# Deviations by square root and reciprocal, attention weights spread by SyncE, and row operations on VectorE in a graph network kernel

### What does this kernel compute?

```python
def _layernorm(x, axis=-1, eps=1e-05):
    m = jnp.mean(x, axis=axis, keepdims=True)
    v = jnp.var(x, axis=axis, keepdims=True)
    return (x - m) / jnp.sqrt(v + eps)
...
    # attention
    alpha = e / denom[dst]
    agg = jax.ops.segment_sum(h[src] * alpha[:, :, None], dst, num_segments=n)
    out = (agg.reshape(n, HEADS * HEAD_DIM) + gat_bias) @ proj_w.T + proj_b
    out = (out - mu) * jax.lax.rsqrt(var + LN_EPS) * ln_gamma + ln_beta
...
    # gated unit
    hv = (1.0 - z) * n + z * hv
...
    x = _layernorm(x + _L0_gnn_ref(x, ...))   # sage convolutions
    x = _layernorm(x + _L1_gnn_ref(x, ...))   # attention
    x = _layernorm(x + _L2_gnn_ref(x, ...))   # MLP
    x = _layernorm(x + _L3_gnn_ref(x, ...))   # message rounds
```

### Which lines change?

Three stages (`sage_first`, `sage_second`, `attend`) take the deviation as a square root on ScalarE and a reciprocal on VectorE, where a logarithm and an exponential on ScalarE stood. In `attend` the two weight tables are loaded by SyncE in one transfer each per group, where GpSimd issued eight each, and the two additions `extra` and `extra2` move from GpSimd to the end of VectorE's half step. In `last_nodes` the subtraction `diff` moves from GpSimd to VectorE. The same edit of the deviation stands in all three stages; it is shown once.

```diff
 # sage_first (sage_second and attend alike, with two square roots)
-                    act.activation(s.log[h % 2][:, :], s.var[h % 2][:, :], ACT.Ln, bias=g.eps[:, 0:1]).then_inc(s.log_done, 1)
-                    act.wait_ge(s.log_done, h - 1)
-                    act.activation(s.rstd[h % 2][:, :], s.log[h % 2][:, :], ACT.Exp, scale=-0.5).then_inc(s.rstd_done, 1)
+                    act.activation(s.std[h % 2][:, :], s.var[h % 2][:, :], ACT.Sqrt, bias=g.eps[:, 0:1]).then_inc(s.std_done, 1)
...
                 if 1 < h:
+                    dve.wait_ge(dev.std_done, h - 1)
+                    dve.reciprocal(dev.rstd[h % 2][:, :], dev.std[h % 2][:, :]).then_inc(dev.rstd_done, 1)
                     dve.wait_ge(dev.rstd_done, h - 1)
...
 # attend
+        def of_heads(table, k):
+
+            return table[:, slots(k)].unsqueeze(1).broadcast_to([HEADS, HEAD_DIM, GROUP])
...
+                    need(sp, msg_done, k - 2)
+                    sp.dma_start(alpha[k % 3][:, :], of_heads(g.alpha, k)).then_inc(alpha_here[k % 3], 16)
+                    need(sp, self_done, k - 2)
+                    sp.dma_start(own_alpha[k % 3][:, :], of_heads(g.own_alpha, k)).then_inc(own_here[k % 3], 16)
...
-                if (k := at(h, -4)) is not None:
-                    load_weights(k)
-                if (k := at(h, 1)) is not None:
-                    landed(pool, rows_here, k)
-                    need(pool, v2_done, k - 2)
-                    pool.tensor_tensor(extra[k % 3][:, :, :], at_dst[k % 2][:, :, :], per_tile(g.row[:, 3, :]), ALU.add).then_inc(extra_done, 1)
-                if (k := at(h, 4)) is not None:
-                    pool.wait_ge(x2_done, k + 1)
-                    need(pool, v3_done, k - 3)
-                    pool.tensor_tensor(extra2[k % 4][:, :, :], x2[k % 2][:, :, :], per_tile(g.row[:, 4, :]), ALU.add).then_inc(extra2_done, 1)
...
                 if (k := at(h, 1)) is not None:
                     dve.wait_ge(u_summed, k + 1)
                     add_pair(out[k % 2], ps_u, 0).then_inc(out_done, 1)
+                    landed(dve, rows_here, k)
+                    dve.tensor_tensor(extra[k % 3][:, :, :], at_dst[k % 2][:, :, :], per_tile(g.row[:, 3, :]), ALU.add).then_inc(extra_done, 1)
+                if (k := at(h, 4)) is not None:
+                    dve.wait_ge(x2_done, k + 1)
+                    dve.tensor_tensor(extra2[k % 4][:, :, :], x2[k % 2][:, :, :], per_tile(g.row[:, 4, :]), ALU.add).then_inc(extra2_done, 1)
...
 # last_nodes
-                if ok(n := h - 3):
-                    pool.wait_ge(cand_done, n + 1)
-                    need(pool, part_done, n - 2)
-                    pool.tensor_tensor(diff[n % 3][:, :], vT[n % 5][:, :], cand[n % 3][:, :], ALU.subtract).then_inc(diff_done, 1)
...
+                if ok(n := h - 3):
+                    dve.wait_ge(cand_done, n + 1)
+                    need(dve, part_done, n - 2)
+                    dve.tensor_tensor(diff[n % 3][:, :], vT[n % 5][:, :], cand[n % 3][:, :], ALU.subtract).then_inc(diff_done, 1)
```

More of the change, by code:

```diff
@@ L432, in __init__ @@
         self.var = [ph.sb(f"{name}_var{b}", [P, count * QUAD]) for b in range(depth)]
-        self.log = [ph.sb(f"{name}_log{b}", [P, count * QUAD]) for b in range(depth)]
+        self.std = [ph.sb(f"{name}_std{b}", [P, count * QUAD]) for b in range(depth)]
         self.rstd = [ph.sb(f"{name}_rstd{b}", [P, count * QUAD]) for b in range(depth)]
         self.squared = [ph.sem(f"{name}_squared{k}") for k in range(count)]
-        self.var_done, self.log_done, self.rstd_done = (ph.sem(f"{name}_{n}") for n in ("var_done", "log_done", "rstd_done"))
+        self.var_done, self.std_done, self.rstd_done = (ph.sem(f"{name}_{n}") for n in ("var_done", "std_done", "rstd_done"))
     def tiles(self, h, k):
@@ L649, in _ @@
                         dve.wait_ge(dev.squared[2], n + 1)
-                    need(dve, dev.log_done, h - 3)
+                    need(dve, dev.std_done, h - 3)
                     dve.tensor_reduce(dev.var[h % 2][:, :], dev.square[(h - 1) % 2][:, :, :], mybir.AxisListType.X, ALU.add
@@ L808, in _ @@
                     two = 2 * QUAD
[L809 to L812, removed]
+                    act.activation(dev.std[h % 2][:, 0:two], dev.var[h % 2][:, 0:two], ACT.Sqrt, bias=g.eps[:, 0:1]).then_inc(dev.std_done, 1)
+                    act.activation(dev.std[h % 2][:, two:], dev.var[h % 2][:, two:], ACT.Sqrt, bias=g.eps[:, 1:2]).then_inc(dev.std_done, 1)
                 if ok(n := h - 2):
@@ L845, in _ @@
                         dve.wait_ge(dev.squared[2], n + 1)
-                    need(dve, dev.log_done, 2 * (h - 3))
+                    need(dve, dev.std_done, 2 * (h - 3))
                     dve.tensor_reduce(dev.var[h % 2][:, :], dev.square[(h - 1) % 2][:, :, :], mybir.AxisListType.X, ALU.add
@@ L864, in _ @@
                 if 1 < h:
+                    dve.wait_ge(dev.std_done, 2 * (h - 1))
+                    dve.reciprocal(dev.rstd[h % 2][:, :], dev.std[h % 2][:, :]).then_inc(dev.rstd_done, 1)
                     dve.wait_ge(dev.rstd_done, h - 1)
@@ L1226, in _ @@
         def _(pool):
[L1227 to L1236, removed]
-            for h in range(-4, halves):
-                if (k := at(h, -4)) is not None:
-                    load_weights(k)
-                if (k := at(h, 1)) is not None:
-                    landed(pool, rows_here, k)
-                    need(pool, v2_done, k - 2)
-                    pool.tensor_tensor(extra[k % 3][:, :, :], at_dst[k % 2][:, :, :], per_tile(g.row[:, 3, :]), ALU.add).then_inc(extra_done, 1)
-                if (k := at(h, 4)) is not None:
-                    pool.wait_ge(x2_done, k + 1)
-                    need(pool, v3_done, k - 3)
-                    pool.tensor_tensor(extra2[k % 4][:, :, :], x2[k % 2][:, :, :], per_tile(g.row[:, 4, :]), ALU.add).then_inc(extra2_done, 1)
+            for h in range(-4, halves):
                 if (k := at(h, 9)) is not None:
@@ L1299, in _ @@
                     act.wait_ge(dev.var_done, h - 1)
-                    act.activation(dev.log[h % 2][:, 0:QUAD], dev.var[h % 2][:, 0:QUAD], ACT.Ln, bias=g.eps[:, 0:1]).then_inc(dev.log_done, 1)
+                    act.activation(dev.std[h % 2][:, 0:QUAD], dev.var[h % 2][:, 0:QUAD], ACT.Sqrt, bias=g.eps[:, 0:1]).then_inc(dev.std_done, 1)
                     e = h % 2
-                    act.activation(dev.log[h % 2][:, QUAD:], dev.var[h % 2][:, QUAD:], ACT.Ln, bias=g.eps[:, e:e + 1]).then_inc(dev.log_done, 1)
-                    act.wait_ge(dev.log_done, 2 * (h - 1))
-                    act.activation(dev.rstd[h % 2][:, :], dev.log[h % 2][:, :], ACT.Exp, scale=-0.5).then_inc(dev.rstd_done, 1)
+                    act.activation(dev.std[h % 2][:, QUAD:], dev.var[h % 2][:, QUAD:], ACT.Sqrt, bias=g.eps[:, e:e + 1]).then_inc(dev.std_done, 1)
                 if (k := at(h, 6)) is not None:
@@ L1336, in _ @@
                 if (k := at(h, 0)) is not None:
-                    landed(dve, alpha_here, k, 16 * HEADS)
+                    landed(dve, alpha_here, k)
                     dve.wait_ge(a_summed, k + 1)
@@ L1340, in _ @@
                     dve.tensor_tensor(msg[k % 2][:, :], ps_a[:, :], alpha[k % 3][:, :], ALU.mult).then_inc(msg_done, 1)
-                    landed(dve, own_here, k, 16 * HEADS)
+                    landed(dve, own_here, k)
                     dve.wait_ge(b_summed, k + 1)
```

### Where does the old version spend its time?

How to read it: one execution, slowest core, us unless ns; L and a number is a source line. 1 busy time by engine, 2 the same in 40 slices (tenths; PEclk the granted TensorE clock), 3 DMA queues, 4 the chain that set the end, 5 groups by cost and what they waited for, 6 DMA issues and landing times. The chain is left out here.

```text
span 5426.1 us, 63320 instructions
## 1 busy us (share of the span) xinstructions
PE 4390.3 (81%) x17634; PEld 2545.8 (47%) x17634; DVE 3825.6 (71%) x5578; ACT 2973.8 (55%) x4750; POOL 3871.5 (71%) x4105
## 2 busy tenths in 40 slices
PE   7799999677775999716766658886999996999997
PEld 4477777555553444304444434443444443444443
DVE  4588888699997666567777759996555553666665
ACT  3488888799997555407666665553222221222222
POOL 2577777488885777528999945556777775777775
PEclk9899999899998999858888879998999997999998
DMA  8677676466653777624444414443333332333331
GB/s 285 231 218 221 218 221 223 154 170 176 176 174 119 225 230 229 177 73 136 132 129 135 128 60 158 162 159 118 101 104 97 103 100 62 99 87 91 92 92 55
DMA packets 558903, 803.23 MB, mean 148 GB/s; under 512 B 97357, under 2 KB 253632, under 8 KB 558558
## 3 DMA queue, kind: packets, MB, share of 16 engines
q1 hardware_dynamic: 433415, 576.58, 33.7%
q0 software_dynamic: 121760, 219.33, 14.2%
q10 hardware_dynamic: 3383, 3.27, 0.2%
HBM read 513.56 MB, written 298.95 MB: 150 GB/s over the span
## 5 line engine op out<-in xcount | busy, mean ns | idle before, releaser
L127 POOL DMA_INDIRECT round_at_src<-x,of_src_s x392 | 398.1, 1016 | 119.5 <-issue 119.2
L127 POOL DMA_INDIRECT round_at_dst<-x,of_dst_s x392 | 383.7, 979 | 123.9 <-issue 118.5
L1258 PE MATMUL attend_ps_w<-w_W_uv,attend_hid 128*128 128x256 f32 x392 | 173.7, 620 | 226.2 <-ACT attend_hid L1308 226.2
L1689 ACT ACTIVATE round_hid<-round_ps_hid,cols_s 128x512 f32<-128x512 f32 x196 | 134.1, 684 | 312.8 <-PE round_ps_hid L1642 310.5
L135 POOL DMA_INDIRECT h<-first_rows,of_goal_s x196 | 226.2, 1154 | 87.3 <-issue 58.8
L1447 POOL TENSOR_TENSOR nodes_rstd<-nodes_shifted,nodes_minus_half 128x4 f32<-128x4 f32 x98 | 135.2, 1380 | 206.3 <-DVE nodes_shifted L1515 206.3
L135 POOL DMA_INDIRECT out<-round_res,of_goal_s x196 | 235.2, 1200 | 54.5 <-issue 53.3
L1231 POOL DMA_DIRECT2D attend_alpha<-alpha x392 | 192.0, 519 | 114.7 <-POOLq L37 114.7
L127 POOL DMA_INDIRECT second_at_src<-h,of_src_s x196 | 211.3, 1078 | 87.6 <-issue 51.1
L135 POOL DMA_INDIRECT x<-attend_rows,of_goal_s x196 | 205.2, 1047 | 95.4 <-issue 52.2
L1745 DVE TENSOR_TENSOR_SCAN round_total<-round_keep,round_total,round_hid 128x512 f32<-128x512 f32 x192 | 241.8, 1276 | 40.1 <-ACT round_hid L1689 32.7
(11 more groups left out here) (380 smaller groups left out, 14556.0 us busy)
## 6 DMA issues: line engine op xcount, KB each, us to landing
x<-first_x SPq DMA_DIRECT2D x196, 256.0 KB
hidden_xT<-in_xT SPq DMA_DIRECT2D x98, 256.0 KB, 4.3
h<-hidden_h POOLq DMA_DIRECT2D x98, 256.0 KB, 4.7
first_xT<-in_xT SPq DMA_DIRECT2D x98, 256.0 KB, 3.0
second_x<-x SPq DMA_DIRECT2D x98, 256.0 KB, 4.0
x<-second_x SPq DMA_DIRECT2D x98, 256.0 KB
scores_x_in<-x SPq DMA_DIRECT2D x98, 256.0 KB
x<-scores_x SPq DMA_DIRECT2D x98, 256.0 KB, 4.2
```

The lines of the kernel that those rows point to most:

```text
L127: pool.indirect_dma_start(out=rows[:, u, :], out_offset=None, in_=table, in_offset=bass.IndirectOffsetOnAxis(ap=index[:, QUAD * n + u:QUAD ...
L1258: last = pe.matmul(psum[:, j, :, :], columns[:, j * P:(j + 1) * P], weights[:, :, :], start=True, stop=True)
L1689: act.activation(hid[k % 2][m][:, :], ps_hid[m][:, :], ACT.Relu, bias=g.col[:, c:c + 1]).then_inc(hid_done, 1)
```

### What were the times without the change?

| what | value |
|---|---|
| time, median of 3 runs | 5424.83 us (5415.62 to 5429.21) |
| profiled execution: time, span | 5428.1 us, 5426.1 us |
| busy: TensorE, VectorE, ScalarE, GpSimd | 4390.3, 3825.6, 2973.8, 3871.5 us |
| `sage_first`, about | 135 to 960 us |
| `sage_second`, about | 960 to 1720 us |
| `attend`, about | 2410 to 3200 us |
| `last_nodes`, about | 3225 to 3720 us |
| both `edge_round`, about | 3730 to 5426 us |
| `attend`, weight transfers issued on GpSimd | 392 of 519 ns (`alpha`), 392 of 507 ns (`own_alpha`) |
| `attend`, additions on GpSimd | 49 of 1314 ns (`extra`), 49 of 1318 ns (`extra2`) |
| `attend`, VectorE and ScalarE busy | 568.84 and 534.01 of 790 us |

### What happened to the run time?

Faster: a run takes 3.7% less time than it did.

The kernel takes 5222.67 us (5220.35 to 5224.82) where the one before takes 5423.61 us: ratio 0.963, with an interval of 0.9614 to 0.9647, so 201 us less. The prediction had forecast 61 us less, 5364 us, with 5300 as the lowest time it allowed.

The account below looks back on a forecast made before the run. GpSimd was taken to bound three of the four changed stages, with VectorE next in the attention and full in the last node stage. 16 + 105 - 60 = 61 us off gave 5364 us, range 5300 to 5415.

Parts of the forecast that it names:

- The step that failed: Last node stage: VectorE, busy 347 of 350 us, takes 98 subtractions of 0.68 us, adding 67; counted as 60 us lost.
- the sum: Whole kernel: 16 us off the first two stages, 105 off the attention, 60 lost in the last node stage: 61 off.
- The term that was mis-sized: Attention: VectorE bounds next, 569 us busy plus 67 additions and 16 reciprocals, 652; about 685 with waits, 105 off.
- The square root: Three stages: one table per stage, dropping two 1.28 us loads per half step, some 270 us of ScalarE in each.
- The first two stages: Both sage stages: dropped loads uncover a full GpSimd, whose indirect transfers stay; 8 us off each.
- The rival named for the other side: Attention's VectorE-ScalarE chain sets its pace: saves 40 us, first two stages nothing, node stage pays 67; 5452 us; slower 0.10.

### Why was the prediction wrong?

**The main cause.** The attention gained 138 of the 201 us. GpSimd had set its pace: sixteen issues, two additions and four scatters filled every group of about 15 us. With the issues and additions moved, VectorE sets it at 12.65 us a group. Neither half of the change gives this alone. With only the deviation changed in the old kernel, 48 groups took 720 us (730 before, 607 with the full change); with the full change but logarithm and exponential kept in the attention they took 679 us, since VectorE then waited 0.9 us a half step for the exponential behind the table loads, and the kernel took 88 us more. So the two halves gain 10 and 51 us alone and 123 together. Of the work on GpSimd the additions weigh more than the issues: with only the additions put back the kernel took 70 us more, because they made VectorE stand, and with only the issues put back 20 us, which is close to the noise.

**The step that failed.** The prediction charged the last node stage 60 us, because VectorE was busy 347 of 350 us there and would get 98 subtractions of 0.68 us more. The stage gained 33 us, so this step is 93 of the 140 us by which the sum fell short. Busy was not work: in nearly every half step one scaling (`res`, a value times its reciprocal deviation) took 1.75 us, where an equal operation takes 0.68, because it started while GpSimd's subtraction ran and stood still until that ended. On VectorE the subtraction costs about 0.60 us from start to start and frees 1.06 us; the half step fell from 4.91 to 4.56 us, where a loop between TensorE and ScalarE seems to bound it. The run that shows it left the subtraction on GpSimd but released it later, and moved one VectorE addition ahead, so that it ran beside VectorE operations that read PSUM or a single SBUF tensor: the scaling fell to 0.68 us all the same, nothing else grew, and the kernel took 5221.7 us, as after the change. In the kernel before, too, the 6 scalings that met no subtraction took 0.685 us, the other 92 took 1.76. So it is not GpSimd's work that cost time but which VectorE operation it met. The row with 1.75 us beside 0.69 us for the same shape stood in the trace of the kernel before; the prediction did not use it.

The Trainium skill, page "SBUF — State Buffer", section "SBUF: two separate sides", describes this as a port pair that VectorE and GpSimd share under "an exclusive lock": a VectorE operation with two SBUF inputs and a GpSimd operation that reads SBUF exclude each other for the whole instruction. The trace agrees where `res` went from 1.75 to 0.68 us. It does not bear out the whole instruction for GpSimd's power on 128x4 elements: an addition on VectorE with two SBUF inputs ran beside its last 0.35 us in 0.68 us, as ever, though the trace's spans on GpSimd are rough.

**The term that was mis-sized.** The bound after the attention's relief was named rightly, VectorE, and 105 us were forecast where 138 came. The sum had 652 us of work on VectorE in a stage of 685; the stage takes 666 (2376 to 3042 us) with VectorE busy 623. VectorE's busy time of before, on which the sum was built, held standing time of the same kind: the scan took 1.40 us on the mean before and takes 1.27 after, and the 7 of 49 scans that overlapped a GpSimd addition took 2.10 us; the attention's first scaled sum (`v2`) took 0.39 and takes 0.35 us per piece. An addition costs 0.60 us in a dense row, not its 0.68, since one operation starts before the last has ended. A reciprocal takes 0.184 us where 0.15 was put. The stage also ran over 790 us before, 804 by the same marks, which makes the 138.

**What held.** The square root needs no load in each half step: one serves both sage stages, another the attention. The page "ScalarE: Activation LUTs" of the Trainium skill, section "Table sets: the hidden batching unit", says that cheap functions such as relu and copy are in every set, and the trace agrees with one load of 1283 ns in the attention where there were 212. The first two stages stayed near what GpSimd allows: with its issue gaps it fills 500 and 499 of 500 us in them after the change too. The second gained 7 us where 8 were forecast; the first gained 22, and no run shows why it gained more.

**The rival named for the other side**, an attention bound by the chain between VectorE and ScalarE, is in part real: with logarithm and exponential kept there and GpSimd relieved, VectorE waited 0.9 us a half step for ScalarE. But the change removes that chain's loads together with GpSimd's work.

### What carries over to other kernels?

Before an engine is called full, compare the mean time of its operations with others of the same shape: one that takes over twice as long, as 1.75 against 0.69 us here, may be standing. Where VectorE and GpSimd both work on SBUF, it matters which operations meet: move GpSimd's work off, or release it when VectorE reads PSUM or a single tensor; both took the scaling from 1.75 to 0.68 us. Two bounds that lie close together should be lifted in one change, as the table loads and GpSimd's queue in the attention: alone they gave 10 and 51 of the 123 us that they gave together.

### What did the runs show of the hardware that was not expected?

- A VectorE operation with two SBUF inputs that starts during a 1.5 us GpSimd subtraction takes 1.75 instead of 0.68 us; one that reads PSUM (0.745 us) or a single SBUF tensor (0.68 us) beside it is not longer.
- Two GpSimd additions in a row held a VectorE operation for the time of both: four pieces took 4.06 instead of 1.14 us. The piece that stood had started 0.58 us before the first addition by the trace, and ended 0.16 us after the second.
- GpSimd's power on 128x4 elements, 1.39 us long, did not do this: the addition `newT`, with two SBUF inputs, ran beside its last 0.35 us in 0.68 us.
- GpSimd's operations were longer too where they started during a VectorE operation with two SBUF inputs: in the kernel before, the 93 subtractions that start during `newT` take 1.49 us and the other 5 take 1.27; the power takes 1.39 us, and 1.01 us in the run where it met only an operation that reads PSUM.
- In the second sage stage, where GpSimd keeps its addition, the mean of the scaled sum rose from 387 to 463 ns a piece. The 38 of 300 pieces that overlap an addition take 1.27 us, the others 0.35 us, so a part of what ScalarE gave free went into standing there.
